# Attention values in 64x32 tiles of the TensorE array, with row sums taken from ScalarE's exponentials

## The edit

The values of an even and an odd group of batches lie side by side in the 32 columns of one weight tile (16 and 16, with zeros for the other group's keys), so a values matmul takes 64 rows of keys, and there are 8 of them where there were 16. There are no columns of ones; each exponential's instruction also writes its row's sum to `sums`, two buffers of one head each, which VectorE inverts in place and SyncE stores. The products in PSUM have two buffers, one for each chunk, of half the size. The scaling by 16 (`WS`) that the ones cancelled moves to the copy of the values in `project`. In `ffn` the loads follow the new layouts of the scratch tensors, in an unrolled loop.

```diff
 # project
-                    nc.scalar.copy(v_sb[:, par, 2 * j:2 * j + 2], v_ps[:, j]).then_inc(v_stored, 1)
+                    nc.scalar.mul(v_sb[:, par, 2 * j:2 * j + 2], v_ps[:, j], 1.0 / WS).then_inc(v_stored, 1)
...
-            nc.gpsimd.memset(keep["vq"][0][:, :, :, DH:], WS)
-            nc.gpsimd.memset(keep["vq"][1][:, :, :, :], WS)
+            for hp in (0, 1):
+                nc.gpsimd.memset(keep["vq"][hp][:, :, :, :], 0.0)
 # attend
-    head_sums = sb("head_sums", [P, B * T // P], f32)
+    sums = sb("sums", [P, 2, S], f32)
-    o_ps = pb("o_ps", [P, G, T], f32)
+    o_ps = pb("o_ps", [P, NCH, G // 2, T], f32)
 # attend, SyncE
-                    sp.dma_start(vq[hp][KB * g:KB * g + KB, :, :, 0:DH],
+                    side = slice(g % 2 * DH, g % 2 * DH + DH)
+                    sp.dma_start(vq[hp][KB * g:KB * g + KB, :, :, side],
                                  src.rearrange("b (c a) d -> a b c d", a=KB)).then_inc(v_in[hp], 16)
 
             def store_out(h):
-                for b in range(BG):
-                    dst = scr["o"][bass.ds(h, 1), :, b::BG, :].rearrange("o m g i -> (o m) g i")
-                    sp.dma_start(dst, o_acc[32 * b:32 * b + DH].rearrange("m g r s -> m g (r s)")).then_inc(o_stored, 16)
-            def store_sums(h):
-                dst = scr["sums"][bass.ds(h, 1)].rearrange("o (g b) i -> (o b) g i", b=BG)
-                sp.dma_start(dst, o_acc[DH::32].rearrange("b g r s -> b g (r s)")).then_inc(sums_out, 16)
-            def load_sums(h):
-                sp.wait_ge(sums_out, 16 * (h + 1))
-                sp.wait_ge(inv_stored, 16 * (h + 1))
-                alone(sp, passage_sp)
-                sp.dma_start(head_sums[:, :], packed(scr["sums"], h)).then_inc(sums_in, 16)
-            def store_inv(h):
+                dst = scr["o"][bass.ds(h, 1)].rearrange("o p g i -> (o p) (g i)")
+                sp.dma_start(dst, o_acc[:, :, :, :].rearrange("p g r s -> p (g r s)")).then_inc(o_stored, 16)
+            def store_inv(h, hp):
                 sp.wait_ge(inv_ready, h + 1)
                 alone(sp, passage_sp)
-                sp.dma_start(packed(scr["inv"], h), head_sums[:, :]).then_inc(inv_stored, 16)
+                dst = scr["inv"][bass.ds(h, 1)].rearrange("o b (r s) -> (o b r) s", r=R)
+                sp.dma_start(dst, sums[:, hp]).then_inc(inv_stored[hp], 16)
...
             sp.wait_ge(o_ready, NCH * H + 3)
-            store_sums(H)
             store_out(H)
-            load_sums(H)
-            store_inv(H)
 # attend, ScalarE
                     nc.scalar.activation(probs[:, pp, u * T:(u + 1) * T], s_ps[:, pp, u], ACT.Exp,
-                                         bias=shift[:, pp, u:u + 1], scale=SOFT).then_inc(exp_done, 1)
+                                         bias=shift[:, pp, u:u + 1], scale=SOFT,
+                                         accum_out=sums[:, hp, step + u:step + u + 1]).then_inc(exp_done, 1)
...
                 nc.scalar.copy(o_acc[:, :, :, cp * CH:cp * CH + CH],
-                               o_ps[:, :, 0:CH * R].rearrange("p g (s r) -> p g r s", r=R)).then_inc(o_ready, 1)
+                               o_ps[:, cp, :, 0:CH * R].rearrange("p g (s r) -> p g r s", r=R)).then_inc(o_ready, 1)
 # attend, VectorE
+            def invert(hp):
+                nc.vector.reciprocal(sums[:, hp], sums[:, hp]).then_inc(inv_ready, 1)
...
                                 turn(k - 1, 1, 1 - cp, CH - 2)
-                    dve.wait_ge(sums_in, 16 * (hh * 2 + hp + 2))
-                    nc.vector.reciprocal(head_sums[:, :], head_sums[:, :]).then_inc(inv_ready, 1)
+                                if cp == 0 and hh + hp:
+                                    invert(1 - hp)
 # attend, TensorE
                 pe.wait_ge(t_done, n * PAIRS + 2)
-                pe.wait_ge(o_ready, n + 2)
+                pe.wait_ge(o_ready, n + 1)
...
                 for bl in range(BG):
-                    for g in range(G):
-                        rows = slice(KB * g, KB * g + KB)
-                        last_ = nc.tensor.matmul(o_ps[32 * bl:32 * bl + 32, g, 0:CH * R], vq[vb][rows, bl, c],
+                    for g in range(G // 2):
+                        rows = slice(2 * KB * g, 2 * KB * g + 2 * KB)
+                        last_ = nc.tensor.matmul(o_ps[32 * bl:32 * bl + 32, buf, g, 0:CH * R], vq[vb][rows, bl, c],
                                                  pt[buf][rows, :, c * KB + bl * R:c * KB + bl * R + R],
                                                  start=(c == 0), stop=(c == NC - 1), skip_group_check=True)
```

More of the change, by code:

```diff
@@ L608, in attend @@
     o_stored = sem("o_stored")
-    sums_out = sem("sums_out")
-    sums_in, inv_ready, inv_stored = sem("sums_in"), sem("inv_ready"), sem("inv_stored")
+    inv_ready = sem("inv_ready")
+    inv_stored = [sem("inv_stored0"), sem("inv_stored1")]
     passage_pe, passage_pool, passage_sp = sem("passage_pe"), sem("passage_pool"), sem("passage_sp")
@@ L624, in load_values @@
                     src = scr["v"][g * BG:(g + 1) * BG, :, bass.ds(h * DH, DH)]
-                    sp.dma_start(vq[hp][KB * g:KB * g + KB, :, :, 0:DH],
+                    side = slice(g % 2 * DH, g % 2 * DH + DH)
+                    sp.dma_start(vq[hp][KB * g:KB * g + KB, :, :, side],
                                  src.rearrange("b (c a) d -> a b c d", a=KB)).then_inc(v_in[hp], 16)
             def store_out(h):
-                for b in range(BG):
-                    dst = scr["o"][bass.ds(h, 1), :, b::BG, :].rearrange("o m g i -> (o m) g i")
-                    sp.dma_start(dst, o_acc[32 * b:32 * b + DH].rearrange("m g r s -> m g (r s)")).then_inc(o_stored, 16)
-            def packed(ap, h):
-                return ap[bass.ds(h, 1)].rearrange("o b (c i) -> (o b c) i", i=B * T // P)
-            def store_sums(h):
-                dst = scr["sums"][bass.ds(h, 1)].rearrange("o (g b) i -> (o b) g i", b=BG)
-                sp.dma_start(dst, o_acc[DH::32].rearrange("b g r s -> b g (r s)")).then_inc(sums_out, 16)
-            def load_sums(h):
-                sp.wait_ge(sums_out, 16 * (h + 1))
-                sp.wait_ge(inv_stored, 16 * (h + 1))
-                alone(sp, passage_sp)
-                sp.dma_start(head_sums[:, :], packed(scr["sums"], h)).then_inc(sums_in, 16)
-            def store_inv(h):
+                dst = scr["o"][bass.ds(h, 1)].rearrange("o p g i -> (o p) (g i)")
+                sp.dma_start(dst, o_acc[:, :, :, :].rearrange("p g r s -> p (g r s)")).then_inc(o_stored, 16)
+            def store_inv(h, hp):
                 sp.wait_ge(inv_ready, h + 1)
                 alone(sp, passage_sp)
-                sp.dma_start(packed(scr["inv"], h), head_sums[:, :]).then_inc(inv_stored, 16)
-            sp.sem_inc(inv_stored, 16)
-            sp.sem_inc(sums_in, 16)
-            sp.sem_inc(o_stored, 16 * G)
+                dst = scr["inv"][bass.ds(h, 1)].rearrange("o b (r s) -> (o b r) s", r=R)
+                sp.dma_start(dst, sums[:, hp]).then_inc(inv_stored[hp], 16)
+            sp.sem_inc(o_stored, 16)
             load_head(sp, scr, keep, 1, 1)
@@ L660, in _ @@
                     sp.wait_ge(o_ready, NCH * h + 3)
-                    store_sums(h)
                     store_out(h)
                     load_values(h + 1, 1 - hp)
-                    load_sums(h)
                     sp.wait_ge(s_ready, HP * (h + 1) + 4)
@@ L667, in _ @@
                     load_positions(sp, scr, e_shift[hp], h + 2, e_in[hp])
-                    store_inv(h)
+                    store_inv(h, hp)
             for h in (H - 2, H - 1):
                 sp.wait_ge(o_ready, NCH * h + 3)
-                store_sums(h)
                 store_out(h)
@@ L674, in _ @@
                     load_values(h + 1, 1)
-                load_sums(h)
-                store_inv(h)
+                store_inv(h, h % 2)
             sp.wait_ge(o_ready, NCH * H + 3)
-            store_sums(H)
             store_out(H)
-            load_sums(H)
-            store_inv(H)
-            sp.wait_ge(inv_stored, 16 * (H + 2))
-            sp.wait_ge(o_stored, 16 * G * (H + 2))
+            for hp in (0, 1):
+                sp.wait_ge(inv_stored[hp], 16 * (H // 2))
+            sp.wait_ge(o_stored, 16 * (H + 2))
         @block.gpsimd
@@ L722, in _, with exps @@
             act.wait_ge(fill_ready, FILLS)
-            def exps(k, pp):
+            def exps(k, pp, hp, step):
                 act.wait_ge(neg_ready, k + 1)
@@ L745, in _ @@
                                 if cp == 0:
-                                    act.wait_ge(o_stored, 16 * G * (hh * 2 + hp + 1))
-                                    act.wait_ge(sums_in, 16 * (hh * 2 + hp + 1))
+                                    act.wait_ge(o_stored, 16 * (hh * 2 + hp + 1))
                                 out_pv(hh * (2 * NCH) + (hp * NCH + cp), cp)
-                            exps(hh * (2 * HP) + (hp * HP + cp * PAIRS + i), i % 2)
-            act.wait_ge(o_stored, 16 * G * (H + 1))
```

(44 more changed lines are left out.)

## The computation

```python
Q, K, V = ...                                        # (b, h, 512, 16) each
scores_K = jnp.einsum('bhqd,bhkd->bhqk', Q, K)
scores_E = rel_to_abs(jnp.einsum('bhqd,rhd->bhqr', Q, E))
att = jax.nn.softmax((scores_K + scores_E) / np.sqrt(dh), axis=-1)
O = jnp.einsum('bhqk,bhkd->bhqd', att, V)
O = O.transpose(0, 2, 1, 3).reshape(Bsz, Tlen, D)
return O @ Wo + bo
```

## Baseline

| | |
|---|---|
| time, median of 3 runs | 2189.99 us (2188.19 to 2190.32) |
| the profiled execution | 2188.55 us; its span 2186.7 us |
| TensorE matmul busy (PE) | 2092.9 us, 96% |
| TensorE weight load busy (PEld) | 1002.2 us, 46% |
| VectorE busy (DVE) | 1712.1 us, 78% |
| ScalarE busy (ACT) | 1108.8 us, 51% |
| GpSimd busy (POOL) | 1028.4 us, 47% |
| mean granted TensorE clock | 0.982 of full speed |

### One profiled run, no edit

One profiled execution on the slowest core, in us unless ns is written; L12 is line 12 of the kernel. 1 busy time (PEld: TensorE's weight loads), 2 busy tenths in 40 slices (PEclk: granted clock), 3 DMA queues, 4 the chain that ended last, 5 costly groups with the idle time before them and its releaser, 6 DMA issues. The chain is left out here.

```text
span 2186.7 us, 95889 instructions
## 1 busy us (share of the span) xinstructions
PE 2092.9 (96%) x41952; PEld 1002.2 (46%) x41968; DVE 1712.1 (78%) x2219; ACT 1108.8 (51%) x2095; POOL 1028.4 (47%) x1339
## 2 busy tenths in 40 slices
PE   7996999999999999999999999999997499999998
PEld 4563333333333333333333333333333266666665
DVE  5684888888888888888888888888884577777775
ACT  3564555555555555555555555555553244444444
POOL 2233666666666666666666666666662000000000
PEclk9998999999999999999999999999999699999999
DMA  5778121232212322123221232212100522322221
GB/s 157 221 245 184 24 48 24 48 60 32 48 24 48 60 30 49 24 48 56 35 49 24 48 53 38 49 24 48 25 14 15 143 72 81 81 81 80 82 87 32
DMA packets 313355, 141.48 MB, mean 65 GB/s; under 512 B 213892, under 2 KB 298500, under 8 KB 312884
## 3 DMA queue, kind: packets, MB, share of 16 engines
q1 hardware_dynamic: 295548, 118.34, 26.2%
q10 hardware_dynamic: 17464, 17.81, 2.6%
HBM read 91.44 MB, written 44.66 MB: 62 GB/s over the span
## 5 line engine op out<-in xcount | busy, mean ns | idle before, releaser
L799 PE MATMUL s_ps<-e_shift,stat_e 128*32 128x512 f16 x12288 | 848.8, 382 | 0.0
L765 DVE TENSOR_REDUCE neg_max<-s_ps 128x2 f32<-128x1024 f32 x512 | 627.1, 1225 | 242.1 <-PE s_ps L815 241.5
L699 POOL TENSOR_TENSOR stat_k<-q_rep,mask_b 128x128 f16<-128x128 f16 x1024 | 479.1, 499 | 507.6 <-PE s_ps L815 506.3
L731 ACT ACTIVATE probs<-s_ps,shift 128x512 f32<-128x512 f32 x1024 | 647.5, 683 | 48.6 <-ACT shift L727 1.5
L771 DVE STREAM_TRANSPOSE pt<-probs 128x1024 f32<-128x1024 f32 x513 | 633.2, 1234 | 0.0
L703 POOL TENSOR_TENSOR stat_e<-q_shift,mask_r 128x1024 f16<-128x1024 f16 x256 | 484.6, 1893 | 0.0
L799 PEld LDWEIGHTS s_ps<-e_shift,stat_e 128*32 128x32 f16 x12288 | 281.4, 96 | 435.4 <-issue 197.5
L831 PE MATMUL o_ps<-pt,vq 32*32 32x256 f32 x16992 | 392.3, 386 | 24.4 <-DVE pt L760 20.2
L727 ACT ACTIVATE shift<-neg_max 128x2 f32<-128x2 f32 x512 | 104.3, 204 | 612.3 <-DVE neg_max L765 612.3
L799 PE MATMUL s_ps<-k_rep,stat_k 128*32 128x512 f16 x4096 | 398.3, 379 | 0.0
L1068 POOL TENSOR_TENSOR rstd<-vare,half 128x4 f32<-128x4 f32 x16 | 16.1, 1006 | 428.2 <-DVE vare L1110 428.2
(11 more groups left out here) (156 smaller groups left out, 1854.9 us busy)
## 6 DMA issues: line engine op xcount, KB each, us to landing
k_rep<-qk_scratch SPq DMA_DIRECT2D x60, 256.0 KB, 5.0
qk_scratch<-qk SPq DMA_DIRECT2D x95, 128.0 KB
x_in<-in_x SPq DMA_DIRECT2D x19, 512.0 KB, 5.8
o_scratch<-o_acc SPq DMA_DIRECT2D x68, 128.0 KB, 3.7
vq<-v_scratch SPq DMA_DIRECT2D x64, 128.0 KB, 4.5
inv<-inv_scratch SPq DMA_DIRECT2D x32, 256.0 KB
pv<-o_scratch SPq DMA_DIRECT2D x32, 256.0 KB
out_x<-y SPq DMA_DIRECT2D x16, 512.0 KB, 3.1
```

What stands on the lines that cost most here:

```text
L699: last_ = nc.gpsimd.tensor_tensor(stat_k[:, slot, u], q, m, ALU.mult)
L731: nc.scalar.activation(probs[:, pp, u * T:(u + 1) * T], s_ps[:, pp, u], ACT.Exp, bias=shift[:, pp, u:u + 1], scale=SOFT).then_inc(exp_done, 1)
L765: nc.vector.tensor_reduce(neg_max[:, pp], s_ps[:, pp], AX.X, ALU.max, negate=True)\
L799: last_ = nc.tensor.matmul(s_ps[32 * g:32 * g + 32, half, u], stat(g), moving(g), start=start, stop=stop, skip_group_check=True)
```

## Measured

Faster: a run takes 5.9% less time than it did.

The changed kernel takes 2060.59 us (median of 4 runs, 2057.07 to 2062.44); the kernel before takes 2189.62 us (4 runs). The ratio is 0.941, with a 95% interval of 0.9393 to 0.9426: 129 us less. The profiled execution took 2057.07 us.

What follows compares the result with a forecast made beforehand. TensorE was taken to bound the attention stage, with VectorE next after about 0.47 us a pair. From 2190 us, 82 off the values and 5 at the stage's end gave about 2105; predicted 2108 us, range 2025 to 2185.

Steps and rivals of the forecast that it cites:

- the main term, 82 us off the values: Attention stage on TensorE: the values matmuls save 0.16 us a pair, over 512 pairs 82 us.
- TensorE sets the pace, and VectorE leaves room: Attention: TensorE runs without gaps, 2.85 us a pair; savings shorten a pair up to VectorE's wait of about 0.47 us.
- The values group goes from 0.66 to 0.50 us by half the records, with the height change as a part of it: Attention values: 0.50 us taken, between 0.33 (cost by records) and 0.66 (by elements streamed); one tile-height change drops out.
- the forecast's floor of 0.33 us: Values group of a pair: what is left of 0.66 us if cost goes by the count of records alone.
- 5 us at the end of the stage, as the sums no longer make a round trip: Between attention's last stores and the next stage's loads: 5 of 9.7 us go, as sums stay on chip.
- ScalarE's sums stay off the path: Attention exponentials: even 0.2 us more on each, for the row sums, should not lengthen the 2.85 us pair.
- The strongest way to the other side: Attention: values take 0.68 us, accumulating exponentials hold TensorE 0.1 us a pair; about 2245 us; slower given 0.17.

## Afterwards

### Why the prediction had the direction right and the gain too small

The prediction was 2108 us, 82 us less than before, in a range of 2025 to 2185; measured were 2060.59 us, 129 less. The time lies in the range; the main term, 82 us off the values, was a third too small. (Its sum, 2190 - 82 - 5, makes 2103, not the 2105 written there; nothing hangs on that.)

The main cause of the 129 us: on TensorE, which sets the pace of the attention, a pair of steps became 0.236 us shorter (medians of 512 pairs), 121 us in all. Of this, 0.114 us lie ahead of the values, because they now have the same tile height as the 64-row scores in front of them; 0.122 us lie in the values group, which has half as many tiles to start and no change of height in front.

- **TensorE sets the pace, and VectorE leaves room.** Right. VectorE waited for scores 242.1 us before and 122.1 us after; it never took over.
- **The values group goes from 0.66 to 0.50 us by half the records, with the height change as a part of it.** This step failed in size and in its parts. The group measured 0.544 us, less of a gain than forecast, and another 0.114 us came off the interval ahead of it (0.340 to 0.226 us), which the prediction had not counted apart: 0.236 us a pair where it had put 0.16. With half the columns in each matmul of the kernel before, the values took 0.453 instead of 0.666 us: streaming is about 0.43 us of it, and the forecast's floor of 0.33 us, a cost by records alone, could not be reached. With half as many 32-row matmuls they took 0.591 us and the interval ahead stayed 0.340. So the halved count, with the change of height still there, is worth 0.075 us a pair (38 us over 512 pairs), and the change of height, dropped after that, 0.114 + 0.047 (82 us): the larger part in this order. Moving the 64-row values behind 128-row scores, which adds two changes of height, made each of two neighbouring groups 0.10 to 0.11 us longer and the values 0.593 us; the kernel took 2216.18 us, more than before the change.
- **Whether the split depends on the order.** No run has 16 values tiles behind scores of their own height, so the shares in the other order stay open. That they can differ is seen at the end of the attention, where values follow values without a change of height, at full clock: there sets of 16 tiles start 0.615 us apart before and sets of 8 tiles 0.432 us apart after, wherever they follow without a gap. With half as many 32-row matmuls, a set of 8 started 0.431 us behind the one before it there. So the count alone makes 0.18 us where no height changes.
- **What the change of height does.** In these traces weight loads go ahead of their matmuls only within one tile height: after the change the values' loads begin 0.20 us ahead of the first values matmul, before it they begin with that matmul. Tiles then start 6.7 ns apart instead of 3.3. Why the loads are held back is not shown: behind a change of height the loads and the first values matmul begin together, 0.32 us after the last 64-row matmul began (0.20 us for that matmul where the height stays), so the late loads and a wait for the 64-row matmuls to finish are not told apart.
- **What the Trainium skill says on this.** "TensorE: Matmul & The Clock Gate", Part 3, The mechanism, says in its list of what overlaps that a weight load overlaps running matmuls only where its row group differs from theirs, and in the text ahead of that list also lets a load go to a background weight buffer. The traces here differ from the list: the values' loads after the change overlap 64-row matmuls on the same rows, and they were held back where the rows were cut into another height. The same page, Measured speedup vs the span model, adds about 4 ns for each further tile. The 8 tiles after the change come near it (23 ns over 7 steps, 3.3 each); the 16 before, with loads that did not go ahead, took 126 ns over 15 steps, 8.4 each. By the page's figure 8 tiles fewer would be worth an estimated 0.03 us a pair; 0.075 us were measured.
- **5 us at the end of the stage, as the sums no longer make a round trip.** Right: the time from the first of the last stores to the next stage's first load went from 9.72 to 3.12 us, 6.6 us less. The values that run on after the last scores added 4.5 us to the gain (18.7 to 14.2 us from their start to the first of those stores), which the prediction left out.
- **ScalarE's sums stay off the path.** Right. The accumulator readout is an instruction of 196 ns and puts the second exponential of a pair about 0.1 us later; without it the kernel takes 2063.55 us (ratio to before 0.9413, 0.9384 to 0.9442), no less than with it. The strongest way to the other side, in which the 64-row tiles take 0.68 us and the sums hold TensorE, did not occur: the values took 0.544 us. Nor does the second output buffer matter: with one, 2059.61 us (0.9403, 0.9375 to 0.9432).
- **Not foreseen:** the last stage takes 3.5 us more (491.84 to 495.35). In it, SyncE issues its twelve first loads in 13.8 us (1559.95 to 1573.70) instead of 9.4. No run tells why.

### What to carry to other kernels

Where small matmuls share the array, a change of tile height between groups is worth dropping (here some 0.16 us of a 2.85 us pair): order and shape them so that neighbours match, and look in the timeline whether a group's weight loads begin before its first matmul. The length of a pipelined group is read from start to start, with the group in front of it included, since a gain can show there. Count apart what a group pays for streamed columns, for starting its tiles, and for its change of height; here one run with half the columns, one with half the count and one with the group moved gave these prices (about 0.43, 0.075 and 0.16 us a pair).

### What the runs showed of the hardware that was not expected

A change of tile height cost TensorE 0.10 to 0.11 us at each place where one was added or dropped (0.216 to 0.320, 0.226 to 0.340 us), and some 0.05 us more in the group of values behind it (0.544 to 0.593 us). The accumulator output of an exponential is a separate instruction on ScalarE, and about half of it (0.11 of 0.196 us, median of 1024) overlaps the exponential in front. In the timeline of ScalarE, before first, then after: before, the two exponentials of a pair take 1.26 us together, so the second starts about 0.58 us behind the first; after, it starts 0.68 us behind.

```profile
1000.84 1.26 ACT L731 ACTIVATE probs<-s_ps,shift 128x512 f32<-128x512 f32 x2
```

```profile
1000.72 0.69 ACT L710 ACTIVATE probs<-s_ps,shift 128x512 f32<-128x512 f32 x1
1001.31 0.19 ACT L710 ACTIVATION_READ_ACCUMULATOR probs<-s_ps,shift 128x1 f32 x1
1001.40 0.68 ACT L710 ACTIVATE probs<-s_ps,shift 128x512 f32<-128x512 f32 x1
```
